# Layer 1's expert results: from slot order with a gather to token order with a scatter

## The reference, cut to the part around the change

The program is two layers of a graph network. Each layer is attention over edges, a linear attention and a mixture of experts. The change is in layer 1's mixture of experts, the last part of the program: each of 3,125 tokens (256 features, f32) goes to the one of 32 experts with the highest logit, and the result is added to the token's own row.

## Time and profile before

| | us |
|---|---|
| Three runs | 2959.52, 2958.16, 2955.76 |
| Median | 2958.16 |
| The profiled execution's own time | 2956.22 |
| Its span in the trace | 2954.6 |

### The profile page before, as it was taken

One profiled execution on the slowest core, in us unless ns is written; L12 is line 12 of the kernel. 1 busy time (PEld: TensorE's weight loads), 2 busy tenths in 40 slices (PEclk: granted clock), 3 DMA queues, 4 the chain that ended last, 5 costly groups with the idle time before them and its releaser, 6 DMA issues. The chain is left out here.

```text
span 2954.6 us, 51147 instructions
## 1 busy us (share of the span) xinstructions
PE 2113.8 (72%) x11892; PEld 1602.5 (54%) x11893; DVE 2083.0 (71%) x4535; ACT 827.2 (28%) x2464; POOL 1452.0 (49%) x1486
## 2 busy tenths in 40 slices
PE   3634887757997289958665599999866298997272
PEld 2322444435776255636565377787755287886262
DVE  5696888888999343345588588888678398777442
ACT  3223444432012212125200467676510000002110
POOL 2477777720000311132553777777467677772324
PEclk9866989988998599979786699999966699887596
DMA  5677999963885378845997788898689345543185
GB/s 173 186 209 210 271 266 267 272 210 113 263 265 167 107 252 271 284 130 171 350 398 264 242 271 275 277 283 277 163 257 283 90 128 140 137 116 87 43 266 172
DMA packets 433982, 635.57 MB, mean 215 GB/s; under 512 B 66625, under 2 KB 314687, under 8 KB 433268
## 3 DMA queue, kind: packets, MB, share of 16 engines
q1 hardware_dynamic: 321536, 344.08, 37.0%
q0 software_dynamic: 82640, 248.85, 28.3%
q10 hardware_dynamic: 29651, 40.89, 3.9%
HBM read 473.70 MB, written 161.26 MB: 215 GB/s over the span
## 5 line engine op out<-in xcount | busy, mean ns | idle before, releaser
L1707 PE MATMUL sum_h_ps<-wide,sum_h_hot 128*128 128x261 f32 x1760 | 402.2, 387 | 41.2 <-ACT wide L1692 21.4
L1707 PEld LDWEIGHTS sum_h_ps<-wide,sum_h_hot 128*128 128x128 f32 x1760 | 330.9, 190 | 112.5 <-DVE wide L1721 31.4
L1664 POOL DMA_INDIRECT wide<-table,src_col x308 | 332.5, 1080 | 94.1 <-issue 81.6
L1801 POOL DMA_INDIRECT wide<-table,al x262 | 263.9, 1007 | 83.1 <-issue 66.8
L1065 POOL DMA_INDIRECT wide<-table,al x272 | 259.0, 952 | 89.2 <-issue 85.0
L1825 PE MATMUL sum_h_ps<-wide,sum_h_hot 128*128 x880 | 268.0, 430 | 39.5 <-DVE sum_h_one L1841 18.3
L1692 ACT ACTIVATE wide<-wide,al 128x129 f32<-128x129 f32 x880 | 278.8, 388 | 0.0
L1201 POOL DMA_INDIRECT wide<-table,src_col x132 | 139.9, 1060 | 173.8 <-POOLq L135 62.3
L1933 PE MATMUL sum_ps<-wide,sum_hot 128*128 128x264 f32 x880 | 209.4, 392 | 21.3 <-issue 7.9
L1086 PE MATMUL score_ps_hd<-wide,score_hot 128*128 x1320 | 210.1, 301 | 0.0
L1933 PEld LDWEIGHTS sum_ps<-wide,sum_hot 128*128 128x128 f32 x880 | 162.4, 190 | 68.3 <-issue 43.5
(11 more groups left out here) (527 smaller groups left out, 4378.4 us busy)
## 6 DMA issues: line engine op xcount, KB each, us to landing
wide<-edge_h SPq DMA_DIRECT2D x220, 264.0 KB, 3.5
edge_h<-wide SPq DMA_DIRECT2D x98, 528.0 KB, 3.5
wide<-kept SPq DMA_DIRECT2D x66, 516.0 KB, 5.3
wide<-edge_rows SPq DMA_DIRECT2D x110, 256.0 KB, 4.6
score_h_hot<-hots SPq DMA_DIRECT2D x220, 128.0 KB, 11.9
kept<-wide ACTq DMA_DIRECT2D x40, 516.0 KB, 8.9
wide<-in_f_w SPq DMA_DIRECT2D x16, 1024.0 KB, 8.5
score_rel<-edge_rows SPq DMA_DIRECT2D x110, 128.0 KB
```

The source lines that it names most:

```text
L1664: pool.indirect_dma_start(rows[w][:, s, 0:RW], None, table, bass.IndirectOffsetOnAxis(ap=K.src_col[:, w * SUB + s:w * SUB + s + 1], axis=0 ...
L1707: ins = pe.matmul(ps[:, u, b, 0:part], lhsT=hot[:, w % QH, s, :], rhs=rows[w][:, s, b * part:(b + 1) * part], start=(s == 0), stop=(s == S ...
L1801: pool.indirect_dma_start(ring[:, b % RING, s, :], None, table, bass.IndirectOffsetOnAxis(ap=K.src_blk[:, b * SUB + s:b * SUB + s + 1], ax ...
```

```diff
@@ an early stage, slots blanked
-        zeros = K.arena_b[:, 5 * 1024:6 * 1024]
+        zeros = K.arena_b[:, 5 * 1024:5 * 1024 + 4 * (D + 1)]
+        nobody = zeros.bitcast(I32).rearrange("p (j d) -> p j d", j=4)[:, :, D]
...
-                sp.wait_ge(s_zeros, 1)
+                sp.wait_ge(s_zeros, 2)
...
+                pool.wait_ge(s_zeros, 1)
+                pool.iota(nobody, [[0, 4]], base=NPAD, channel_multiplier=0).then_inc(s_zeros, 1)
@@ finish_route_l1
+        row = K.tab2
+        row_id = K.arena_b[:, 0:NT * (D + 1)].bitcast(I32).rearrange("p (t c) -> p t c", t=NT)[:, :, D]
...
-                sp.dma_start(K.tab2[:, t, :], K.table2[c * U * P:(c + 1) * U * P, :].rearrange("(t p) r -> p t r", p=P)).then_inc(s_own[c], 16)
+                sp.dma_start(K.tab2[:, t, 0:D], K.table2[c * U * P:(c + 1) * U * P, 0:D].rearrange("(t p) r -> p t r", p=P)).then_inc(s_own[c], 16)
...
+            pool.iota(row_id, [[P, NT]], base=0, channel_multiplier=1).then_inc(s_id, 1)
+            pool.wait_ge(s_id, 1)
             pool.wait_ge(s_slot, 1)
             for t in range(NT):
-                pool.indirect_dma_start(K.slots1, bass.IndirectOffsetOnAxis(ap=K.slot_to[:, t:t + 1], axis=0), K.xn[:, t, :], None).then_inc(s_sent, 16)
+                pool.indirect_dma_start(K.slots1, bass.IndirectOffsetOnAxis(ap=K.slot_to[:, t:t + 1], axis=0), row[:, t, :], None).then_inc(s_sent, 16)
@@ experts_l1
-        sizes = {"rows": D, "w": 2 * F1 + D, "xs_t": 2 * P, "h_t": P, "y": D}
+        sizes = {"rows": D + 4, "w": 2 * F1 + D, "xs_t": 2 * P, "h_t": P, "y": D}
...
+        token = K.arena_a[:, 0:Q * (D + 4)].bitcast(I32).rearrange("p (q n) -> p q n", q=Q)
+        to = st.sbuf("to", [P, Q], I32)
...
-                act.dma_start(rows[:, q, :], K.slots1[bass.ds(j * P, P), :]).then_inc(s_in[q], 16)
+                act.dma_start(rows[:, q, 0:D + 1], K.slots1[bass.ds(j * P, P), :]).then_inc(s_in[q], 16)
...
                 dve.wait_ge(s_h, j + 1)
+                if not (isinstance(i, int) and i == 0):
+                    dve.wait_ge(s_out[q], 16 * i)
+                dve.tensor_copy(to[:, q:q + 1], token[:, q, D:D + 1])
                 dve.tensor_copy(xs_t[:, q, :], ps_t[:, q % U2, 0:2 * P]).then_inc(s_xt, 1)
...
-                if stored:
-                    dve.wait_ge(s_out[q], 16 * i)
                 dve.tensor_scalar(y[:, q, :], ps_y[:, q % U2, 0:D], 0.0, None, ALU.max).then_inc(s_yb, 1)
...
-                    pool.dma_start(K.y_slots1[bass.ds(j * P, P), :], y[:, q, :]).then_inc(s_out[q], 16)
+                    pool.indirect_dma_start(K.y_tokens, bass.IndirectOffsetOnAxis(ap=to[:, q:q + 1], axis=0), y[:, q, :], None,
+                                            bounds_check=NPAD - 1, oob_is_err=False).then_inc(s_out[q], 16)
@@ combine_l1
+        @block.sync
+        def _(sp):
+            for c in range(NT // U):
+                sp.dma_start(y[:, c * U:(c + 1) * U, :], K.y_tokens[c * U * P:(c + 1) * U * P, :].rearrange("(t p) d -> p t d", p=P)).then_inc(s_y[c], 16)
...
-            for t in range(NT):
-                pool.indirect_dma_start(y[:, t, :], None, K.y_slots1, bass.IndirectOffsetOnAxis(ap=K.slot_to[:, t:t + 1], axis=0)).then_inc(s_y[t // U], 16)
...
-        @block.sync
-        def _(sp):
+        @block.scalar
+        def _(act):
             for c in range(NT // U):
-                sp.wait_ge(s_sum, c + 1)
+                act.wait_ge(s_sum, c + 1)
...
-                sp.dma_start(out[c * U * P:(c * U + whole) * P, :].rearrange("(t p) d -> p t d", p=P), y[:, c * U:c * U + whole, :]).then_inc(s_out, 16)
+                act.dma_start(out[c * U * P:(c * U + whole) * P, :].rearrange("(t p) d -> p t d", p=P), y[:, c * U:c * U + whole, :]).then_inc(s_out, 16)
@@ build
-        K.slots1 = prog.dram("slots1", [T1 * P, D])
-        K.y_slots1 = prog.dram("y_slots1", [T1 * P, D])
+        K.slots1 = prog.dram("slots1", [T1 * P, D + 1])
+        K.y_tokens = prog.dram("y_tokens", [NPAD, D])
```

More of the change, by code:

```diff
@@ L206, in chunk_invert, with chunk_norm @@
     dve.scalar_tensor_tensor(T["shift"][:, part], T["mean"][:, part], -1.0, T["rstd"][:, part], ALU.mult, ALU.mult).then_inc(s_rstd, 1)
-def chunk_norm(act, K, T, c, s_var, s_std, s_rstd, s_xn):
+def chunk_norm(act, K, T, c, s_var, s_std, s_rstd, s_xn, out):
     part = slice(c * U, (c + 1) * U)
@@ L214, in chunk_norm @@
     for t in range(c * U, (c + 1) * U):
-        act.activation(K.xn[:, t, :], K.x[:, t, :], ACT.Identity, scale=T["rstd"][:, t:t + 1], bias=T["shift"][:, t:t + 1]).then_inc(s_xn, 1)
+        act.activation(out[:, t, 0:D], K.x[:, t, :], ACT.Identity, scale=T["rstd"][:, t:t + 1], bias=T["shift"][:, t:t + 1]).then_inc(s_xn, 1)
 def items_project_l0(prog, K, A):
@@ L2060, in _ @@
             for c in range(chunks):
-                chunk_norm(act, K, T, c, s_var, s_std, s_rstd, s_xn)
+                chunk_norm(act, K, T, c, s_var, s_std, s_rstd, s_xn, K.xn)
                 for t in range(c * U, (c + 1) * U):
@@ L2751, in finish_route_l1 @@
         logits, tmp, hot, total = (K.al[:, k * WIDE:(k + 1) * WIDE].rearrange("p (t e) -> p t e", e=E1) for k in range(4))
-        upto, before, placed = (K.arena_b[:, k * WIDE:(k + 1) * WIDE].rearrange("p (t e) -> p t e", e=E1) for k in range(3))
-        passed = K.arena_b[:, 3 * WIDE:3 * WIDE + T1 * E1].rearrange("p (j e) -> p j e", e=E1)
+        row = K.tab2
+        row_id = K.arena_b[:, 0:NT * (D + 1)].bitcast(I32).rearrange("p (t c) -> p t c", t=NT)[:, :, D]
+        work = K.xn[:, :, :].rearrange("p t d -> p (t d)")
+        upto, before, placed = (work[:, k * WIDE:(k + 1) * WIDE].rearrange("p (t e) -> p t e", e=E1) for k in range(3))
+        passed = work[:, 3 * WIDE:3 * WIDE + T1 * E1].rearrange("p (j e) -> p j e", e=E1)
         best, pick, slot = (st.sbuf(n, [P, NT]) for n in ("best", "pick", "slot"))
@@ L2764, in finish_route_l1 @@
         s_own = [st.sem(f"own{c}") for c in range(chunks)]
+        s_id = st.sem("id")
         s_sent = st.sem_sw("sent")
@@ L2803, in _ @@
                     pe.wait_ge(s_xt, t - 1)
-                pe.transpose(ps_x[:, t % 2, 0:P], K.xn[:, t, 0:P], K.ident[:, :])
-                pe.transpose(ps_x[:, t % 2, P:D], K.xn[:, t, P:D], K.ident[:, :]).then_inc(s_turn, 1)
+                pe.transpose(ps_x[:, t % 2, 0:P], row[:, t, 0:P], K.ident[:, :])
+                pe.transpose(ps_x[:, t % 2, P:D], row[:, t, P:D], K.ident[:, :]).then_inc(s_turn, 1)
                 if t >= 1:
@@ L2822, in _ @@
             for c in range(chunks):
-                chunk_norm(act, K, T, c, s_var, s_std, s_rstd, s_xn)
+                chunk_norm(act, K, T, c, s_var, s_std, s_rstd, s_xn, row)
                 for t in range(c * U, (c + 1) * U):
@@ L2991, in turned, with result @@
                 dve.wait_ge(s_h, j + 1)
+                if not (isinstance(i, int) and i == 0):
+                    dve.wait_ge(s_out[q], 16 * i)
+                dve.tensor_copy(to[:, q:q + 1], token[:, q, D:D + 1])
                 dve.tensor_copy(xs_t[:, q, :], ps_t[:, q % U2, 0:2 * P]).then_inc(s_xt, 1)
-            def result(i, q, stored=True):
+            def result(i, q):
                 j = i * Q + q
                 dve.wait_ge(s_y, j + 1 + Q)
-                if stored:
-                    dve.wait_ge(s_out[q], 16 * i)
                 dve.tensor_scalar(y[:, q, :], ps_y[:, q % U2, 0:D], 0.0, None, ALU.max).then_inc(s_yb, 1)
@@ L3009, in turn @@
                     back = (i, q - 1) if q else (i - 1, Q - 1)
-                    result(*back, stored=not (isinstance(i, int) and back[0] == 0))
+                    result(*back)
             dve.sem_inc(s_xt, U2)
@@ L3041, in combine_l1 @@
         y = K.xn
-        s_y = [st.sem_sw(f"y{c}") for c in range(NT // U)]
+        s_y = [st.sem(f"y{c}") for c in range(NT // U)]
         s_sum, s_out = st.sem("sum"), st.sem("out")
         block = st.block()
+        @block.sync
+        def _(sp):
+            for c in range(NT // U):
+                sp.dma_start(y[:, c * U:(c + 1) * U, :], K.y_tokens[c * U * P:(c + 1) * U * P, :].rearrange("(t p) d -> p t d", p=P)).then_inc(s_y[c], 16)
         @block.gpsimd
@@ L3054, in _ @@
             for c in range(NT // U):
-                dve.wait_ge(s_y[c], 16 * U)
+                dve.wait_ge(s_y[c], 16)
                 part = y[:, c * U:(c + 1) * U, :]
                 dve.tensor_tensor(part, part, K.x[:, c * U:(c + 1) * U, :], ALU.add).then_inc(s_sum, 1)
-        @block.sync
-        def _(sp):
+        @block.scalar
+        def _(act):
             for c in range(NT // U):
-                sp.wait_ge(s_sum, c + 1)
+                act.wait_ge(s_sum, c + 1)
                 whole = U if c < NT // U - 1 else U - 1
-                sp.dma_start(out[c * U * P:(c * U + whole) * P, :].rearrange("(t p) d -> p t d", p=P), y[:, c * U:c * U + whole, :]).then_inc(s_out, 16)
-            sp.dma_start(out[(NT - 1) * P:N, :], y[0:NLAST, NT - 1, :]).then_inc(s_out, 16)
-            sp.wait_ge(s_out, 16 * (NT // U + 1))
```

(3 more changed lines are left out.)

## The result

The changed kernel takes 2941.09 us (median of six runs, 2932.96 to 2947.72) against 2957.92 us for the kernel before (six runs, 2955.76 to 2959.52): 16.8 us less. The ratio is 0.9941, 95% interval 0.9923 to 0.9960, so between 12 and 23 us. The profiled execution took 2947.72 us with a span of 2946.1 us. It was the slowest of the six, and its first scatter of the routing stage came at 2784.35 us, 10.8 us later than in the profile before (2773.53 us). Stages are therefore compared by their lengths, not by their clock times.

The account below looks back on a forecast made before the run. The prediction took the last stage to be bound by GpSimd's gathers and the expert stage by its loads, with GpSimd next. Its sum was 2958 - 16 - 5 + 1 = 2938 us, range 2927 to 2949 us.

Parts of the forecast that it names:

- The last stage, foretold 16 us less: Last stage: five plain loads replace GpSimd's gather, making it a stage of bandwidth; 27 us instead of 43.5 us, 16 us off.
- The expert stage, foretold 5 us less: Expert stage: about 4.1 MB less written, worth 14 us at 292 GB/s, of which only some 5 us are kept.
- is bound by its loads: Expert stage before the change: limited by its loads, transfers busy 0.91, about 1.5 us a tile for 448 KB.
- take over as the limit: Expert stage: GpSimd's scatters, with wait and loop nearly as long as the tile, become the limit; some 5 of 14 us kept.
- GpSimd as the price: Expert stage: a scatter costs GpSimd 1.03 us plus 0.29 us of issue, 1.32 us a tile against the present 1.5 us.
- The 1 us: Cost of the 1028-byte rows and the two small number patterns: about 1 us together, added to the time.
- The strongest rival: Expert stage: bounded scatter takes 2.0 us a tile, stage grows 28 us, kernel 2970 us; chance of slower by over 0.2%: 0.04.

## Why the prediction was right, and where two of its terms were not

The prediction gave 2938 us (2927 to 2949) and a faster kernel; measured were 2941.09 us against 2957.92 us. The main cause of the gain is the last stage. Before, GpSimd gathered 25 blocks of 128 rows one behind the other, each with 0.95 us of descriptor making (the median; the mean is 1.02 us) and 0.30 us of issue; plain loads of token-ordered results end that chain. The stage went from 43.6 to 22.4 us. With only that stage replaced in the old kernel, which then reads the results in slot order, it takes 22.4 us too, and that kernel took 2935.75 us against 2962.88 us; with only the gather put back into the changed kernel the stage takes 43.8 us, and the kernel 2967.45 us, no faster than before.

**The last stage, foretold 16 us less, gave 21.2 us.** The mechanism was right, the size off: the prediction added 5 us for the first landing, the last addition and the last landing to 22 us of transfer at 292 GB/s. Measured are 22.4 us in all at a mean of 289 GB/s. The loads come behind each other on one queue, each chunk is added and stored while the next land, and the rate rises above the mean: two slices of 6.4 us there show 352 and 383 GB/s. That makes up for the slower start and end.

**The expert stage, foretold 5 us less, came out 1.7 us longer.** Two steps failed here. The first is that the stage "is bound by its loads", so that writing 4.1 MB less would free time; the second is that GpSimd, with its scatters, would take over as the limit. The transfer engines were indeed busy 0.93 of the time before, at 298 GB/s, but TensorE hardly waited for their data. Who waited for whom on TensorE's matmuls between 2826 and 2890 us of the kernel before (us in total, times, longest):

```profile
PE moe_ps_y L2934 <- ACT wide L2980: 6.6, 24, 0.5
PE moe_ps_y L2934 <- DVE wide L2992: 0.6, 3, 0.2
```

No load stands there. Of the steps that bring weights into TensorE one waited for a landing in these 64 us:

```profile
PEld moe_ps_t L2919 <- DMA wide<-slots: 0.3, 1, 0.3
```

The bytes fell by 4 MB and the busy share from 0.93 to 0.86 in the stage's middle, and the pace stayed at 38 tiles in 60 us, 1.58 us a tile, before and after (the prediction had reckoned with 1.5 us). What set it is ScalarE's instruction sequence. One tile of the changed kernel, in order of time (start us, us, what):

```profile
2897.66 0.61 PE L2938 MATMUL moe_ps_h<-wide 128*128 128x128 f32 x4
...
2897.98 0.36 ACT L2991 ACTIVATE wide<-moe_ps_h,moe_b 64x128 f32<-64x128 f32 x1 [1.13 <-PE moe_ps_y L2945]
...
2898.21 0.35 ACTq L2974 DMA_DIRECT2D wide<-slots  x1
...
2899.42 0.36 ACT L2991 ACTIVATE wide<-moe_ps_h,moe_b 64x128 f32<-64x128 f32 x1 [1.08 <-PE moe_ps_y L2945]
...
2899.84 0.30 PEld L2945 LDWEIGHTS moe_ps_y<-wide 128*128 128x128 f32 x2 [0.27 <-ACT wide L2991]
```

The product that the second activation reads was done at 2898.27 us, and the activation starts at 2899.42 us. The matmul that the brackets name is one of eight tiles earlier and had long ended. Between the two activations ScalarE's sequencer prepares and issues a row load and reads the tile's expert number into a register; the instructions of the read and of the issue, 2860 to 2900 us (min/median/max ns, first and last start):

```profile
L2974 ACTq DMA_DIRECT2D wide<-slots x26: 344/349/350, 2860.1 to 2899.7; - x26
```

```profile
L2988 ACTq FUSED_REGOPS  x50: 37/98/152, 2860.5 to 2899.0; - x50
L2988 ACTq TENSOR_LOAD <-expert_at x25: 285/296/633, 2860.6 to 2898.7; - x25
```

They follow one another, 1.44 us from activation to activation here. The mean is higher because a read took up to 633 ns instead of 296, and the turn of the loop, every eighth tile, brings about 1.8 us. With the read of the expert number left out, so that every tile gets the bias of expert 0, the expert stage fell from 102.3 to 92.6 us with the same bytes and the same scatters, 45 tiles in 60 us instead of 38.

In the kernel before the read was not taken out, but its trace shows the same sequence, as full as after. Its 40 tiles from the activation at 2831.83 us to the one at 2894.39 us took 62.6 us, and in them ScalarE's sequencer never paused for more than 0.19 us between two instructions; 40 such tiles of the changed kernel took 62.3 us with the same longest pause. Without the read the pauses reached 1.47 us. The reads of these 40 tiles of the kernel before:

```profile
L2977 ACTq TENSOR_LOAD <-expert_at x40: 284/316/682, 2832.5 to 2893.7; - x40
```

The loads may not be far behind as a limit: with the read left out, TensorE began to wait for weights to land at 297 GB/s, the rate at which the kernel before already ran. So taking out the read in the kernel before might have gained little; no run shows it.

The Trainium skill, DMA: Bandwidth & Descriptors, section Latency and other measured facts, gives such a register read a floor of about 600 ns. Here the load instruction itself has a median of 296 ns and reached 633 ns at most; only with its register work around it (0.59 us from 2895.63 to 2896.22 us of the changed kernel) does it come near that figure.

**GpSimd as the price, foretold at 1.32 us a tile, cost 0.986 + 0.30 = 1.29 us.** That term was right, but it fits under the 1.58 us of the tile, so GpSimd did not become the limit there. Its price shows only at the end. There the last eight tiles, written out with constant addresses, come faster, and the scatters fall behind. The end of the stage before, the last result and the last store:

```profile
2902.77 0.42 DVE L2999 TENSOR_SCALAR wide<-moe_ps_y 128x256 f32<-128x256 f32 x1 [0.38 <-PE moe_ps_y L2934]
...
2903.90 0.54 POOL L3033 DMA_DIRECT2D y_slots<-wide  x1 [0.26 <-issue]
```

and after:

```profile
2913.52 0.42 DVE L3011 TENSOR_SCALAR wide<-moe_ps_y 128x256 f32<-128x256 f32 x1 [0.38 <-PE moe_ps_y L2945]
2913.97 0.99 POOL L3045 DMA_INDIRECT y_tokens<-wide,moe_to  x1 [0.30 <-DVE wide L3011]
2915.26 0.99 POOL L3045 DMA_INDIRECT y_tokens<-wide,moe_to  x1 [0.30 <-issue]
2916.55 0.98 POOL L3045 DMA_INDIRECT y_tokens<-wide,moe_to  x1 [0.30 <-issue]
```

From last result to last issue it is 1.13 us before and 3.03 us after. These 1.9 us are the stage's growth; up to the last result it takes 92.4 us before and 92.1 us after. Up to the last result the stage varies between profiles (92.2 to 94.1 us in the seven that keep the read), but the stretch from last result to last issue was 1.1 us in all three profiles with plain stores and 2.8 to 3.0 us in all five with the scatter.

**The sum.** Foretold were 16 + 5 - 1 = 20 us less. The 1 us, the price of the 1028-byte rows and the small number patterns, came out at about that size: the routing stage, which makes and scatters these rows, took 113.4 us for 112.3 us. The traces show 21.2 - 1.7 - 1.1 = 18.4 us less in the three stages, the medians 16.8 us, and 18.4 us lies inside their interval of 12 to 23 us. The two errors, 5 us too little in one stage and 7 us too much in the other, nearly cancelled; that the forecast came within 3 us is luck to that extent. The strongest rival, a kernel of 2970 us because a scatter with a bound takes 2.0 us a tile, did not come: at 0.986 us the scatter with a bound took no longer than the 1.015 us of one without.

## What to carry to other kernels

A chain of indirect transfers that GpSimd makes one by one is worth moving into a stage that takes longer per block of 128 rows than the 1.29 us that GpSimd needs for one transfer, so that the stage at the end reads plainly: here 43.6 us became 22.4 us. A high busy share of the transfer engines is no proof that a stage waits for them; look whether the reader ever waits for a landing, and if not, follow the sequencers that issue transfers between their other work. Here 4 MB fewer brought nothing while such a sequence set the pace.

## What the runs showed of the hardware

- Rows that the bound drops are not moved: in the expert stage GpSimd's queue moved 7.34 MB before and 3.30 MB after, and 3,200 rows of 1 KiB are 3.28 MB. They save GpSimd no time: a scatter had a mean of 0.986 us over the 56 tiles, with a bound, against 1.015 us for the 25 scatters without one.
- A read of one number into a register of ScalarE took 284 to 682 ns over 40 tiles of the kernel before, the issue of a row load beside it 344 to 360 ns.
- The kernels vary more from execution to execution than the first runs let think: the kernel before took 2955.76 to 2959.52 us in six runs, 2954.45 to 2970.65 us in thirteen others and 2951.5 to 2968.43 us in eighteen more. Much of it arises far ahead of the change: layer 1's middle stage starts between 2086.1 and 2101.0 us in the eight profiles. A gain of 10 us is read better from stage lengths.
- Moving all tables of the kernel before by 4 MB in memory changed nothing that the times show (ratio 0.9997, 0.9981 to 1.0014).
